# When the lent weights are read again, and how many unread products stand around the last inverse

## The edit

The second and third of the three reads are both issued after the routing weights (`wexp`) are ready and after the first gather into each of the three row buffers has landed; the first read stays where it was. Before, the second was issued as soon as the stores of the normalised rows had landed. The unread products before the last inverse go from 14 to 20 and those behind it from 10 to 17.

```diff
             gate(1)
             sp.wait_ge(R[1]["used"], QUARTERS)
             load_again(0)
-            for b in range(GR):
-                sp.wait_ge(G_store[1][b], 16 * (T // GR))
+            sp.wait_ge(R[1]["wexp"], 1)
+            for s in range(U):
+                sp.wait_ge(F_row[1][s], 16)
             load_again(1)
-            sp.wait_ge(R[1]["wexp"], 1)
             load_again(2)
             ffn(1)
...
             prefix(3)
-            fill(14, bank[7])
+            fill(20, bank[7])
             inverse(3)
-            fill(10, bank[7])
+            fill(17, bank[7])
             ffn(1)
```

## The computation

```python
def _L0_ffn_ref(x, gate_w, expert_w):
    gate_logits = jnp.einsum('bsh,he->bse', x, gate_w)
    top_vals, top_idx = jax.lax.top_k(gate_logits, TOP_K)
    probs = jax.nn.softmax(top_vals, axis=-1)
    onehot = jax.nn.one_hot(top_idx, E, dtype=x.dtype)
    w_e = jnp.einsum('bsk,bske->bse', probs, onehot)
    expert_out = jnp.einsum('bsh,eho->bseo', x, expert_w)
    return jnp.einsum('bseo,bse->bso', expert_out, w_e)
...
x = x + 0.5 * _L0_ffn_ref(_layernorm(x, axis=-1), ...)
x = x + _L0_attn_ref(_layernorm(x, axis=-1), ...)
x = x + 0.5 * _L0_ffn_ref(_layernorm(x, axis=-1), ...)
```

## Where the time went without the edit

| what | value |
|---|---|
| time, median of 3 runs | 531.48 us (530.98 to 534.83) |
| the profiled execution: its time, its span | 532.44 us, 530.7 us |
| TensorE busy | 489.6 us, 92% of the span |
| TensorE's share of the chain that ended last | 86% |
| the 14 unread products before the last inverse | from 370.05 us, 3.42 us |
| first turning of layer 2 (L1085) | at 384.93 us, after 5.70 us idle |
| granted clock, 370 to 375 us | 1.00 |
| the same, 378 to 390 us | 0.50 |

### Profiler output for the unedited kernel

How to read it: one execution, slowest core, us unless ns; L and a number is a source line. 1 busy time by engine, 2 the same in 40 slices (tenths; PEclk the granted TensorE clock), 3 DMA queues, 4 the chain that set the end, 5 groups by cost and what they waited for, 6 DMA issues and landing times.

```text
span 530.7 us, 8748 instructions
## 1 busy us (share of the span) xinstructions
PE 489.6 (92%) x2626; PEld 359.1 (68%) x2627; DVE 286.1 (54%) x827; ACT 216.9 (41%) x384; POOL 216.6 (41%) x265
## 2 busy tenths in 40 slices
PE   4988899999999998999999999999499999999980
PEld 3656688888888886655655655455388888888860
DVE  2487796223535466565686676658527222626254
ACT  2476474333333343463474564443123333333320
POOL 6440467666767641211101100000347666767530
PEclk9997799999999999999999999999779999999996
DMA  8998145547776620110101001002655457878756
GB/s 247 362 367 342 53 131 181 170 162 237 237 244 208 197 68 37 41 40 1 61 20 41 20 21 41 20 22 80 231 185 162 164 168 238 279 275 271 238 186 237
DMA packets 36318, 83.36 MB, mean 157 GB/s; under 512 B 7003, under 2 KB 7003, under 8 KB 36288
## 3 DMA queue, kind: packets, MB, share of 16 engines
q0 software_dynamic: 14720, 45.73, 26.5%
q1 hardware_dynamic: 21040, 37.23, 20.3%
q10 hardware_dynamic: 528, 0.02, 0.1%
HBM read 53.59 MB, written 33.03 MB: 163 GB/s over the span
## 4 chain that ended last, share of the span: by engine, by line
PE 86%; DVE 7%; DMA 4%; issue 1%; ACT 1%; POOLq 0%; DVEq 0%; ACTq 0%; SPq 0%
PE bank L1199 14%; PE bank L1201 14%; PE bank L1200 14%; PE bank L1251 11%; PE bank L1085 10%; PE bank L1230 6%; PE bank L1325 5%; PE bank L1091 3%; PE bank L1265 2%; PE bank L1107 2%; PE bank L1224 2%; DMA fbuf<-xn_rows,row_int 2%; DVE xres L890 1%; DMA xres<-in_L_attn_x 1%; PE bank L1171 1%
## 5 line engine op out<-in xcount | busy, mean ns | idle before, releaser
L1199 PE MATMUL bank<-w_hi,rbuf 128*128 x312 | 130.8, 419 | 0.0
L864 DVE TENSOR_TENSOR rbuf<-bank,rbuf 128x512 fp32r<-128x512 f32 x78 | 53.9, 691 | 142.1 <-ACT rbuf L497 142.1
L1201 PE MATMUL bank<-w_hi,rbuf 128*128 x312 | 123.8, 397 | 0.0
L1200 PE MATMUL bank<-w_lo,rbuf 128*128 x312 | 123.4, 396 | 0.0
L375 POOL DMA_INDIRECT fbuf<-xn_rows,row_int x78 | 80.1, 1027 | 95.8 <-ACT fbuf L503 38.0
L503 ACT COPY fbuf<-bank 128x512 f32<-128x512 f32 x78 | 45.8, 587 | 159.9 <-PE bank L1201 159.9
L381 POOL DMA_INDIRECT y_rows<-fbuf,row_int x78 | 89.4, 1146 | 37.8 <-issue 20.7
L907 DVE TENSOR_REDUCE rmax<-bank 128x2 f32<-128x512 f32 x64 | 42.7, 688 | 49.0 <-PE bank L1230 48.9
L1201 PEld LDWEIGHTS bank<-w_hi,rbuf 128*128 128x128 f32 x312 | 59.2, 190 | 14.6
L1251 PE MATMUL bank<-fbuf,vaug 128*32 128x256 f32 x256 | 66.9, 385 | 0.7 <-ACT fbuf L551 0.6
L1200 PEld LDWEIGHTS bank<-w_lo,rbuf 128*128 128x128 f32 x312 | 59.2, 190 | 10.4
(11 more groups left out here) (214 smaller groups left out, 540.6 us busy)
## 6 DMA issues: line engine op xcount, KB each, us to landing
fbuf<-y_rows SPq DMA_DIRECT2D x44, 256.0 KB, 4.0
w_raw<-in_L_ffn_expert_w POOLq DMA_DIRECT2D x8, 1024.0 KB, 10.3
xres<-in_L_attn_x SPq DMA_DIRECT2D x4, 1024.0 KB, 11.8
xn_rows<-fbuf SPq DMA_DIRECT2D x16, 256.0 KB, 6.9
xn_rows<-w_raw SPq DMA_DIRECT2D x16, 256.0 KB, 2.0
out<-xres SPq DMA_DIRECT2D x16, 256.0 KB, 3.7
o_t<-y_rows SPq DMA_DIRECT2D x12, 256.0 KB, 5.3
w_raw<-in_L_ffn_expert_w SPq DMA_DIRECT2D x3, 1024.0 KB, 5.7
```

Source lines behind the costliest of these rows:

```text
L864: nc.vector.tensor_tensor(xt_lo[s], bank[s][:], xt_hi[s].bitcast(F32), ALU.subtract).then_inc(F[k]["lo"], 1)
L1199: nc.tensor.matmul(bank[U + s][:], xt_hi[s][:, cols], w_hi[:, w_cols(off, c)], start=(c == 0), stop=False)
L1200: nc.tensor.matmul(bank[U + s][:], xt_hi[s][:, cols], w_lo[:, w_cols(off, c)], start=False, stop=False)
L1201: mm = nc.tensor.matmul(bank[U + s][:], xt_lo[s][:, cols], w_hi[:, w_cols(off, c)], start=False, stop=(c == DC - 1))
```

## On the chip

Run time went down by 0.85%.

The changed kernel takes 527.70 us (median of 12 runs, 525.73 to 530.24) against 531.88 us before (median of 12 runs, 530.82 to 534.95): a ratio of 0.9915 with a 95% interval of 0.9894 to 0.9935. It is faster by 0.85%; of the old time the interval makes 3.5 to 5.6 us. The profiled execution took 527.82 us, its span is 526.1 us.

A forecast was written before the change was run, and what follows sets the result against it. Layer 2 was taken as bound by TensorE's start, waiting for the first gathered tile, and its clock. Gains of 2.9 us (read) and 2.6 us (clock) sum to 5.5 us, giving 526.0 us from 531.88, range 523.6 to 529.0.

The forecast's parts named there:

- What bounds the stretch: Layer 2 from 384.93 us: TensorE works almost without a gap, so an earlier start or higher clock reaches the end nearly whole.
- The gather waits for the read's bytes: Ahead of layer 2's first gather: one 1.05 MB read fewer at 357 GB/s, so it lands 2.9 us earlier, about 382 us.
- The clock: Layer 2's start: some 5.7 us of work at half speed lose about 2.8 us; 20 products close the gap, gaining 2.6.
- The idle time that stays: About 2 us of TensorE idle time stays and the clock may fall briefly, so 2.6 of 2.8 us was counted.
- The end of the kernel: Gains at layer 2's start were to reach the end nearly whole; the moved read, needed by tile 6, costs nothing there.
- The way to end slower: Back-to-back reads delay gathers of tiles 3 to 5 by 5.9 us, clock falls again: 534.5 us; chance of slower 0.04.

## Afterwards

### Why the kernel became faster, and what of the forecast held

The main cause is the second of the three 1 MB reads of weights, which no longer stands in front of the first gathers of layer 2. With the reads moved alone the kernel took 528.35 us (ratio 0.9939, interval 0.9915 to 0.9962); with the unread products added alone it took 532.26 us (1.0002, 0.9981 to 1.0022); with both 527.70 us (0.9915, 0.9894 to 0.9935). So the move of the read accounts for most or all of the gain, the products gain nothing without it, and the 0.65 us between the reads alone and both are not resolved, as the two intervals overlap.

The forecast was a gain of 5.5 us, 2.9 from the read and 2.6 from the clock; the medians give 4.18 us. The outcome that it called likeliest, faster by over 1% (0.50), did not come: 0.85% falls in the next one, within 1% (0.46).

- **What bounds the stretch: held up to the last product.** The forecast said that layer 2 begins when its first gathered tile lands, and that TensorE then works without a gap, so that an earlier start reaches the end. In the two profiles, from the last inverse to the last copy of a product it was 139.97 us before and 134.99 us after, and the 4.98 us between them are the 2.74 us of the earlier start and the 2.24 us of the clock.
- **The gather waits for the read's bytes: held.** Forecast were 2.9 us, one read at 357 GB/s; measured were 2.74 us (the first turning came 9.84 us behind the start of the inverse before and 7.10 us after; 6.68 to 6.75 us in three other kernels with that read moved). In the 3.0 us that begin 4.0 us behind the start of the inverse the reads had 99.0% of the DMA engines before and 47.7% after. With the first read moved too it was 6.13 us. The way there was not quite that the gather waits for all of the bytes: before, its first packet came 4.4 us behind its issue, and from then on the gathers and the rest of the second read shared the engines; after, the first packet came 2.8 us behind the issue. The Trainium skill's page "DMA: Bandwidth & Descriptors", section "Queues, rings and completion order", says that a DMA engine takes turns between the queues that have work for it, a packet at a time. From 382.1 to 385.1 us the trace before agrees: 268 packets of the reads and 179 of the gathers. From 379.1 to 382.1 us, all behind the gather's issue at 377.43 us, it shows no such turns: 531 packets of the reads against 2 of the gathers (the profile's packets, about 2 KB each; whether the page's are the same, no run shows). There the measurement decides; why the gathers began so late stays open.
- **The clock: the size nearly held, partly by luck; the cause given is not shown.** The forecast put 2.6 us of its 5.5 on the clock and gave them to the added products, which were to close the 1.62 us gap ahead of the inverse. Measured were 2.24 us. The forecast took all work at half clock to last twice as long; a turning took 1.09 us at 0.50 and 0.63 us at 1.00. But with the reads moved and the old 14 and 10 products, layer 2 also began at a clock of 1.00 in the profile: the 1.62 us gap brought the clock to 0.50 and it was back before the rows landed. In that execution the step from "the gap ahead of the inverse brings the clock down" to "so layer 2's start is slow" failed. With the products alone that gap was closed and the clock stayed at 1.00 through the inverse, and yet layer 2 began at half speed, behind 5.27 us of idle time: there it is the long wait for the rows that made the start slow, and the moved read is what shortens it. In the kernel before, the clock was at 0.50 from 377 us on and stayed there through the wait. With 20 products ahead of the inverse and only 10 behind it, the clock fell in the 3.62 us that remained and the start was slow again (7.25 us from the first to the third turning, against 5.02). With 14 ahead and 17 behind, it fell early, came back, and cost nothing (527.78 us). What stays open is how often the clock comes back in time without the added products: with the reads moved alone, the profiled execution was the fastest of four and had the highest mean granted clock (0.974; the others 0.971, 0.971 and 0.967, the changed kernel's twelve 0.973 to 0.980).
- **The idle time that stays: the forecast was too careful.** It feared that about 2 us of idle time would bring the clock down for a while. In the changed kernel's profile 2.38 us stayed, and the clock held 1.00.
- **The end of the kernel: missing from the sum.** The forecast let the gain reach the end nearly whole. In the profile VectorE waited 1.28 us in mid-tail for the last rows, and the tail, from the last copy of a product to the end, was 1.19 us longer (16.83 for 15.64 us). The wait is there, at 0.97 to 1.61 us, in four of the five kernels with the read moved, but none with 20 products ahead and 10 behind; with the products alone, where the reads were not moved, it is 0.80 us. So it is not tied to the reads alone; what sets it stays open, and no run was made for it.
- **The way to end slower: it did not come.** The two reads back to back were to hold up the gathers of tiles 3 to 5. Behind the start TensorE waits for nothing, and the turnings follow each other at 3.24 us (386.40, 389.64 us). VectorE did not wait for a read before the low parts of the three experts either.

### What to carry to other kernels

Ask of every transfer that is needed late whether one that is needed at once is issued behind it; two reads of 1 MB, the first of which VectorE used 23 us behind the first gather's issue (400.6 against 377.43 us), cost the first rows of a stage 3.7 us here (the first turning came 9.84 against 6.13 us behind the start of the last inverse). Unread products that end long before the landing of what TensorE waits for are worth nothing: with 5.27 us of idle time behind them they gained none here, and in the profile of the reads moved alone the clock was back without the added ones. Test such a change by its parts, and read the traces from a common event, here the start of the last inverse, since a shift of 0.8 us from before that point is no work of the change.

### What was not expected of the hardware

- The granted clock fell behind a gap of 1.60 to 1.62 us ahead of the inverse in each of the three kernels that kept 14 products there, and held 1.00 through 2.38 us in the changed kernel. A shorter gap went with a fall, a longer one with none. The Trainium skill's page "TensorE: Matmul & The Clock Gate", section "Part 1: The HAM clock gate", says that the chip's watch on activity runs freely and does not start with the kernel, so that the moment of a change varies. One profile for each kernel cannot show that.
- The clock can come back before the first needed instruction: with the read moved and 14 unread products ahead of the inverse and 17 behind it, it was 0.56 from 378 to 380 us and 1.00 from 380 to 381 us, with layer 2's first turning at 381.21 us. With 14 and 10 it was 0.50 from 378 to 379 us and 0.99 from 379 to 380 us, although TensorE had had no work since 378.56 us.
- The gathers issued behind two reads on another queue moved 2 packets in 3.0 us, and 179 beside 268 of the reads in the next 3.0 us.
